# Loads of an adjacency matrix on one DMA queue, and on two

**Profile.** The page is one execution under the profiler, slowest core; times in us unless marked ns, Lnnn a source line. Parts: engine busy times, 40 slices in busy tenths (PEclk is TensorE's granted clock), DMA queues, the critical chain, the costliest instruction groups (busy, mean ns, idle before and its releaser), DMA issues.

```text
span 184.2 us, 2388 instructions; the slowest of 8 cores (181.9 to 184.2 us)
## 1 busy us (share of the span) xinstructions
PE 169.0 (92%) x903; PEld 142.9 (78%) x903; DVE 141.2 (77%) x145; ACT 111.6 (61%) x135; POOL 1.1 (1%) x8
## 2 busy tenths in 40 slices
PE   7706999999999999999989999997999999999981
PEld 2605868888888888889868887886898888888980
DVE  0361695987979779897688877975998998789961
ACT  3130677657665856685377656565865947488921
POOL 2000000000000000000000000000000000000000
PEclk9985899999999999999999999999999999999999
DMA  5999999999999999999999999999999999999110
GB/s 128 274 303 350 352 327 340 365 322 347 343 347 338 337 344 335 346 304 331 322 336 337 352 328 345 348 337 342 349 331 348 339 336 342 342 322 298 49 55 28
DMA packets 10722, 56.74 MB, mean 308 GB/s; under 512 B 1126, under 2 KB 2504, under 8 KB 5592
## 3 DMA queue, kind: packets, MB, share of 16 engines
q1 hardware_dynamic: 10712, 56.60, 91.9%
HBM read 55.96 MB, written 0.64 MB: 307 GB/s over the span
## 4 chain that ended last, share of the span: by engine, by line
PE 56%; DMA 36%; DVE 3%; ACT 2%; SPq 1%; issue 1%
PE acc L413 47%; DMA raw<-adj_t 29%; PE ps_h L392 7%; DMA items<-item_t 7%; DVE adj_lo L539 2%; ACT adj_hi L481 1%; PE ps_y L434 1%; PE acc L425 1%; SPq L335 1%; DVE h_sum L523 0%; ACT squares L487 0%; DVE y L547 0%; SPq L348 0%; DVE o L560 0%; SPq L323 0%
## 5 line engine op out<-in xcount | busy, mean ns | idle before, releaser
L481 ACT CAST adj_hi<-raw 128x1250 fp32r<-128x1250 f32 (+4 forms) x87 | 95.9, 1140 | 46.3 <-DMA raw<-adj_t 46.1
L539 DVE TENSOR_TENSOR adj_lo<-raw,adj_hi 128x1250 fp32r<-128x1250 f32 (+4 forms) x87 | 112.9, 1335 | 13.1 <-ACT adj_hi L481 12.8
L413 PE MATMUL acc<-adj_hi,h_lo 128*128 128x496 f32 (+3 forms) x237 | 61.1, 360 | 1.7 <-ACT adj_hi L481 1.7
L413 PE MATMUL acc<-adj_lo,h_hi 128*128 128x496 f32 (+3 forms) x237 | 60.3, 357 | 0.1
L413 PE MATMUL acc<-adj_hi,h_hi 128*128 128x496 f32 (+3 forms) x237 | 59.2, 352 | 0.0
L413 PEld LDWEIGHTS acc<-adj_lo,h_hi 128*128 128x128 f32 (+1 forms) x237 | 39.7, 189 | 8.5 <-DVE adj_lo L539 3.0
L413 PEld LDWEIGHTS acc<-adj_hi,h_lo 128*128 128x128 f32 (+1 forms) x237 | 39.6, 189 | 7.9 <-issue 2.7
L413 PEld LDWEIGHTS acc<-adj_hi,h_hi 128*128 128x128 f32 (+1 forms) x237 | 39.8, 189 | 5.9
L392 PE MATMUL ps_h<-item_side,items 128*128 128x128 f32 (+1 forms) x158 | 24.2, 305 | 7.5 <-DMA items<-item_t 7.5
L392 PEld LDWEIGHTS ps_h<-item_side,items 128*128 128x128 f32 (+1 forms) x158 | 22.1, 215 | 9.8 <-DMA items<-item_t 6.5
L523 DVE TENSOR_TENSOR h_sum<-ps_h,item_side 128x512 f32<-128x512 f32 (+2 forms) x21 | 13.8, 657 | 20.1 <-PE ps_h L392 20.1
(11 more groups left out here) (16 smaller groups left out, 7.7 us busy)
## 6 DMA issues: line engine op xcount, KB each, us to landing
raw<-adj_t SPq DMA_DIRECT2D x39, 1024.0 KB, 23.5
items<-item_t SPq DMA_DIRECT2D x8, 512.0 KB, 21.2
raw<-adj_t SPq DMA_DIRECT2D x2, 784.0 KB, 27.9
raw<-adj_t SPq DMA_DIRECT2D x3, 512.0 KB, 23.5
raw<-adj_t SPq DMA_DIRECT2D x2, 640.0 KB, 9.0
raw<-adj_t SPq DMA_DIRECT2D x1, 1183.0 KB, 27.1
raw<-adj_t SPq DMA_DIRECT2D x1, 927.0 KB, 25.4
raw<-adj_t SPq DMA_DIRECT2D x1, 912.0 KB, 22.1
```

The lines of the kernel that those rows point to most:

```text
L413: last = nc.tensor.matmul(acc[s][:, 0:rows], weights[0:unit.parts, h_slot, unit.b0 + b, :], moving[0:unit.parts, at:at + rows], start=not ...
L481: nc.scalar.copy(split_of(adj_hi, u), raw_of(UNITS[u])).then_inc(hi_ready, 1)
L539: nc.vector.tensor_tensor(split_of(adj_lo, u), raw_of(UNITS[u]), split_of(adj_hi, u).bitcast(FP32), ALU.subtract).then_inc(lo_ready, 1)
```

**Old kernel.**

| | us |
|---|---|
| median of 3 runs (lowest to highest) | 185.95 (185.56 to 186.7) |
| the profiled execution, its own time | 185.99 |
| its span on the slowest core (core 2); all cores | 184.2; 181.9 to 184.2 |
| TensorE matmul busy on core 2 | 169.0 (92%) |
| VectorE busy | 141.2 (77%) |
| ScalarE busy | 111.6 (61%) |
| GpSimd busy | 1.1 (1%) |
| the loads' queue: share of 16 DMA engines | 91.9%, 56.60 MB |

**Reference program.**

```
h = item_feat @ W_item.T + b_item            # (10000, 128)
b = x @ W_user.T + b_user                    # (10000, 128)
y = x + relu(adj @ h + b)                    # adj: (10000, 10000), float32
out = (y - mean(y)) / sqrt(var(y) + 1e-5)    # over the 128 columns of a row
```

**Change tried.** The chunks with odd numbers in the laps 1 to 3 (chunks 11 to 39, fifteen of the 53) are issued by GpSimd, each after the same wait on `lo_ready`; SyncE issues all others and the pieces of item_feat. Each queue has 16 load semaphores of its own.

```diff
+def by_pool(c):
+    return 0 < CHUNKS[c].lap < TAIL_LAP and c % 2 == 1
+
+BY_POOL = [c for c in range(len(CHUNKS)) if by_pool(c)]
+BY_SP = [c for c in range(len(CHUNKS)) if not by_pool(c)]
+
+def place_of(c):
+    queue = BY_POOL if by_pool(c) else BY_SP
+    return queue, queue.index(c)
...
+        pool_loaded = [sem(f"pool_loaded{i}") for i in range(LOADS)]
...
+        def loaded_of(c):
+            return (pool_loaded if by_pool(c) else raw_loaded)[place_of(c)[1] % LOADS]
...
+        def load_chunk(queue, c):
+            chunk = CHUNKS[c]
+            order, k = place_of(c)
+            before = max(RAW_BEFORE[c], FIRST_UNIT_OF_CHUNK[order[k - LOADS]] if k >= LOADS else -1)
+            if before >= 0:
+                queue.wait_ge(lo_ready, before + 1)
...
+            queue.dma_start(raw[0:chunk.parts, chunk.at:chunk.at + chunk.words], src[:, 0:chunk.words]
+                         ).then_inc(loaded_of(c), 16)
...
-                load_chunk(c)
+                if not by_pool(c):
+                    load_chunk(sp, c)
...
+            for c in range(len(CHUNKS)):
+                if by_pool(c):
+                    load_chunk(pool, c)
...
-                        act.wait_ge(raw_loaded[c % LOADS], 16 * (c // LOADS + 1))
+                        act.wait_ge(loaded_of(c), 16 * (place_of(c)[1] // LOADS + 1))
```

More of the change, by code:

```diff
@@ L307, in raw_of @@
             return raw[0:unit.parts, unit.at:unit.at + unit.words]
+        def loaded_of(c):
+            return (pool_loaded if by_pool(c) else raw_loaded)[place_of(c)[1] % LOADS]
         def split_of(part, u):
             return part[0:UNITS[u].parts, SPLIT_AT[u]:SPLIT_AT[u] + UNITS[u].words]
+        def load_chunk(queue, c):
[4 more added lines that the diff above has]
+                queue.wait_ge(lo_ready, before + 1)
+            src = adj_t[chunk.dram:chunk.dram + chunk.parts * chunk.pitch].rearrange("(p w) -> p w", p=chunk.parts)
+            queue.dma_start(raw[0:chunk.parts, chunk.at:chunk.at + chunk.words], src[:, 0:chunk.words]
+                         ).then_inc(loaded_of(c), 16)
         @block.sync
@@ L325, in load_items @@
                              ).then_inc(item_loaded[i % ITEM_SLOTS], 16)
[L327 to L336, removed]
             sp.dma_start(item_side[:, :], item_consts).then_inc(item_side_loaded, 16)
```

**After the run.** Change in run time: +5.4%.

The kernel with two queues takes 196.61 us (median of 4 runs, 195.75 to 197.19) against 185.9 us: the ratio is 1.0542, with a 95% interval of 1.0497 to 1.0587. The profiled execution took 195.75 us; its cores span 191.9 to 194.0 us, and its slowest is core 1.

The account below looks back on a forecast made before the run. From 20 us on, TensorE's matmuls and the DMA engines at about 340 GB/s were taken to bound the kernel nearly equally. One unrecovered stall gave 185.95 + 4 = 190.0 us, range 185.2 to 195.0.

Parts of the forecast that it names:

- no rate would be gained: DMA engines, 20 to 120 us: already busy at about 340 GB/s, no byte removed, so no gain in rate.
- go past chunks that are needed sooner: Near 20 us, chunks 11 and 13 (part of 15) overtake SyncE's queue, delaying chunks 7 to 10 by 6.2 us.
- can't win such stalls back: After the stall TensorE is full, so the loss stays, except 1 to 2 us of stalls that would have come later.
- TensorE stalls some 4 to 5 us once: Between 30 and 50 us: 6.2 us of delay against 1 to 2 us of slack for chunks 7 to 10.
- Later laps should be in balance: Laps after the first stall: GpSimd's queue runs ahead, SyncE's keeps the engines full; no further loss claimed.

**Why the prediction was wrong.**

The forecast was 190.0 us, in a range up to 195.0 us, and slower as the likeliest; the kernel took 196.61 us.

What held: that no rate would be gained. The loads move some 340 GB/s on one queue and on two, and end near 170 us in both. The Trainium skill, "DMA: Bandwidth & Descriptors", section "Issuing engines are not separate DMA queues", says that loads from different issuing engines run on the same 16 DMA engines and interleave; this trace agrees, with those 340 GB/s. It also held that GpSimd's chunks would go past chunks that are needed sooner (the last three of the first filling of the buffer landed 4.5, 6.6 and 8.2 us later than before, where 6.2 us was forecast), and that TensorE, nearly full, can't win such stalls back.

The step that failed: "TensorE stalls some 4 to 5 us once", with "Later laps should be in balance: GpSimd's queue runs ahead, SyncE's keeps the engines full". The one stall came, somewhat smaller: 3.2 us between 40 and 80 us, on the mean of the cores. But TensorE stood still for another 4.7 us between 80 and 160 us. The engines were kept full, but with the wrong chunks. GpSimd's short queue lands its chunks in 11.5 us (median on the slowest core), some 13.6 us (mean over the cores) before ScalarE and VectorE split them for TensorE, while SyncE's queue, long and with the items in it, takes 28 to 29 us for the chunk that TensorE's splits wait for. At an unchanged rate, what lands early is paid for by what lands late: the second chunk that SyncE issues in each of the three laps of the buffer landed 7.0, 9.7 and 9.5 us later than in the kernel before (means). And the delay stays as long as there are two queues, as GpSimd's chunks run ahead in every lap: with two queues in the first of these laps alone it was 7.7 us there and only 0.5 and 0.7 us in the next two.

The forecast also left out that TensorE would have no reserve afterwards. In the kernel before a lap of loads takes 33 to 34 us (means over the cores), TensorE's work on it 31.0 us. Before, TensorE was far enough behind the loads to wait for splits only 0.7 us in all (mean); once a stall has used that up, it has to wait in the laps that follow. This reading fits the times, but was not tested by itself.

While both queues have work, each gets about half of the engines (49.8% and 49.7% between 56 and 67 us on the slowest core). The Trainium skill, "DMA: Bandwidth & Descriptors", section "Queues, rings and completion order", says that a DMA engine takes turns between the queues it has work for; this trace agrees, with the 49.8% and 49.7%.

The main cause of the 10.7 us is this order: in each lap with two queues, loads that are needed later take engine time from the load that is needed next, and TensorE's waits for splits grow by 7.1 us. Runs beside the kernel before (187.94 us on that chip) show it:
- With the same fifteen chunks on ScalarE's queue instead of GpSimd's the loss is there again (ratio 1.0482, against 1.0542), so it is not GpSimd's way of issuing.
- With all chunks after the first three on GpSimd's queue, in one order, the ratio is 1.0125, and TensorE stands still for nothing between 40 and 160 us on the slowest core, and for at most 2.1 us on the others.
- With the same fifteen chunks on GpSimd's queue, but each issued only when six more blocks are split, it is 1.0131; the chunks then land 1.0 us ahead of their use instead of 13.6 us.
- With two queues in the second filling of the buffer alone (five chunks on GpSimd's), it is 1.0104, and no core's TensorE stands still between 80 and 160 us. That run is what I had forecast for the whole change: one stall, 3.51 us on its slowest core.

The sizes: TensorE's waits for splits rose from a mean of 0.7 us to 7.8 us over the cores, which is 7.1 us of the 9.7 us by which the mean span grew (183.0 to 192.75 us). TensorE's waits for items fell by 0.6 us (7.64 to 7.06), and its busy time, for the same 903 matmuls, grew by 3.2 us (168.8 to 172.0), so that the three add up to the 9.7 us. Why the busy time grew was not tested. The clock can explain some of it: the mean granted clock fell from 0.964 to 0.957 of full speed over the cores, which would be some 1.2 us (an estimate: 0.007 x 172).

The range failed by the same step: its upper end, 195.0 us, had room for a larger single stall, not for stalls in three laps.

**What to carry to other kernels.**

Where one queue carries loads in the order of use and the DMA engines are already full, ask what a second queue could add. Here it added no rate; it took half of the engines for what stood in it, though that was needed 13.6 us later. If a stream has to be split, hold back the queue that runs ahead: here that took the loss from 5.4% to 1.3%. Before moving part of a stream, ask which load is needed next and how much stands before it on its own queue at half rate, and ask it in the steady state, lap after lap, not only where the new queue starts. A steady DMA rate says nothing on whether the right bytes came: compare when the same load lands before and after, and look for waits that are as long in total but fewer and longer (33 waits of at most 3.3 us became 12 of at most 6.5 us on one core here).

**What the runs showed that was not expected.**

GpSimd's queue carried the chunks as fast as SyncE's: with all chunks but the first three on it (48.61 MB) the kernel still moved 336 to 338 GB/s in the body and TensorE had no idle time on the slowest core from 40 to 160 us. Its issues cost GpSimd some 0.54 us each (8.1 us for fifteen in the kernel after), and none of them is on the chain of waits that ended last. At the start one core lost time in that run: with the chunks on a queue of their own TensorE's longest single wait for the items, which are needed first, was 12.5 us on the slowest core, against 6.3 us on the slowest core of the kernel before. On the other seven cores it was 3.9 to 6.3 us, so the sharing of the engines alone does not explain it.
